# The one-hot compare of a DLRM tower: eight tensor_scalar become one tensor_tensor

## The chip, the cores and the metric

One core of one Trainium2 chip. The metric is the device time of one execution in microseconds; the figure of the kernel before is the median of three runs.

## The reference

For each of 2048 samples, 26 embedding rows of 128 numbers are fetched from 26 tables, put beside the dense row, and all 351 dot products of pairs are formed. They go, with the dense row, through a tower of three layers.

```python
e = jnp.stack([tbl_0[ids[:, 0]], ..., tbl_25[ids[:, 25]]], axis=1)
T = jnp.concatenate([r_dense[:, None, :], e], axis=1)          # 2048 x 27 x 128
Z = jnp.einsum('bnd,bmd->bnm', T, T)
z = Z[:, iu0, iu1]                                             # pairs above the diagonal
h = jnp.concatenate([z, r_dense], axis=1)                      # 351 + 128 = 479
h = jnp.maximum(h @ W_top1 + b_top1, 0.0)                      # 512
h = jnp.maximum(h @ W_top2 + b_top2, 0.0)                      # 256
y = h @ W_top3                                                 # 1
```

## The kernel before

The samples are worked in 16 tiles of 128, two tiles a unit, so 8 units u = 0 to 7; l is the tile within the unit. Of the 26 tables, 16 are fetched row by row by GpSimd's indirect DMA (L425), 16 gathers a tile, and each group of three or four is turned by TensorE (`turn`, L773) and copied into `T` by ScalarE (L625). The other ten tables have 1000 rows; they lie in SBUF as 125 partitions of 8 chunks, split into a high and a low part (`tab_hi`, `tab_lo`; VectorE L445 and L456, ScalarE L593), and are looked up by matmul: VectorE compares the ids, made relative to the partition (`ids_near`, f16), with the number of a chunk, and writes 1.0 or 0.0 into `hot`, 125 x 256 for each of 8 chunks (`compare`, L474). TensorE multiplies `tab_hi` and `tab_lo` of each chunk with it, 16 matmuls a look-up (`look`, L763). In unit 0 three tables that are not yet split are looked up whole (L754).

`hot` has two slots. `compare(u, at)`, for at = 0 to 9, waits until look-up at-2 is done (`hot_looked`) and releases look-up at (`hot_ready`). Each unit's look-ups go in the groups (0, 1), (2, 3), (4, 5), (6, 7), (8,), (9,); each group fills a bank of the ring `look_ps`.

When a tile's part of `T` is complete, `products` (L790) forms the dot products in four blocks b = 0 to 3, alternately in banks 0 and 1 of `gram_ps`; VectorE evicts each block to `gram` (`gram_out`, L497), and block b waits for the eviction of block b-2. The dots go to DRAM and come back in pair order; `layer1` (L810) and `layer2` (L820) of a unit follow one and two units later, and VectorE does the last layer (`y_out`, L507, L511). `dense_out` (L487) copies the dense rows out of `T`.

The order on each engine is written out by hand. On TensorE one turn of the loop over u is: turn, layer2 of unit u-2, products of the first tile, turn, look-ups 0 to 5 of unit u+1 with a turn in between, layer1 of unit u-1 with two turns, products of the second tile, two turns, look-ups 6 and 7, two turns, look-up 8, a turn, look-up 9. VectorE in the same turn: four evictions, compares 2 to 5 of unit u+1, `y_out` of unit u-2, compares 6 and 7, `dense_out`, four evictions, compares 8 and 9, compare 0 of unit u+2, `dense_out`, compare 1. At u = 0 three table splits (`lead`, `rest`) stand between compares 6 to 9 on VectorE.

At the start banks of `gram_ps` also serve to spread and turn the ids (L858, L869); `ids_t_ready` reaches 8 when ScalarE has read them all.

Of the kernel before, what the change touches and what calls it, by code (L numbers as in the profile page):

```python
# [10 lines left out]
ALU = mybir.AluOpType  # L11
ACT = mybir.ActivationFunctionType

P = 128
# [25 lines left out]
def pair_weight_pieces(nv, half, per_chunk):  # L40

    def triu(n, m):
        return n * nv - n * (n + 1) // 2 + m - n - 1

    pieces = []
    for m in range(nv - 1):
        pieces.append((triu(m, m + 1), min(half, nv - 1 - m), m // per_chunk, m % per_chunk * half, 1))
    for n in range(half):
        pieces.append((triu(n, nv - half + n), 1, (nv - 1) // per_chunk, (nv - 1) % per_chunk * half + n, 1))
        m = nv - half + n
        while m < nv - 1:
            cnt = min(nv - 1 - m, per_chunk - m % per_chunk)
            pieces.append((triu(n, m + 1), cnt, m // per_chunk, m % per_chunk * half + n + nv - m - 1, half - 1))
            m += cnt  # L60
    return pieces


def dlrm_tower(nc, r_dense, ids, tables, W1, b1, W2, b2, W3, out):
# [3 lines left out]
    NV = NT + 1  # L68
# [3 lines left out]
    UNITS = TILES // 2  # L72
    END = UNITS - 1
    Q = 2 * P
    NJ, NI = 4, P // 4
    F1C, F2C = F1 // P, F2 // P
    PC = -(-PAIRS // P)
    MC = NV // PC
    KP = MC * HALF
    K = ONEHOT  # L80
# [6 lines left out]
    NR = len(rounds)  # L87
    flat = [n for r in rounds for n in r]
    place = {n: i for i, n in enumerate(flat)}
    dense_round = [r for r in range(NR) if 0 in rounds[r]][0]  # L90
    V = tables[onehot[0]].shape[0]
    CH = 8
    VP = V // CH
    VP16 = VP // 16 * 16
    assert VP * CH == V and VP <= P and V <= 2048 and D == P and F1C == 4 and F2C == 2 and K % 2 == 0
    assert NV % 2 == 1 and MC * PC == NV and KP <= P and 18 * NV <= 512 and dense_round == NR - 1
    w1_pieces = pair_weight_pieces(NV, HALF, MC)
    STORED = 16 * NJ
    SHUFFLED = 16 * (PC + 1)
# [5 lines left out]
    with ExitStack() as ctx:  # L105
        def sb(name, shape, dt):
            return ctx.enter_context(nc.sbuf_tensor(name, shape, dt))

        def psum(name, shape, dt):
            return ctx.enter_context(nc.psum_tensor(name, shape, dt))  # L110

        def sem(name):
            return ctx.enter_context(nc.semaphore(name))
# [4 lines left out]
        hot = sb("hot", [P, 2, CH, Q], F32R)  # L118
# [13 lines left out]
        ids_near = sb("ids_near", [P, 2, K, Q], F16)  # L132
# [10 lines left out]
        def table_at(region, first):  # L143
            return region[:, first:first + CH * D].rearrange("p (c d) -> p c d", c=CH)
# [8 lines left out]
        look_ps = psum("look_ps", [P, RING, 512], F32)  # L153
        gram_ps = psum("gram_ps", [P, 2, 512], F32)
        mlp_ps = psum("mlp_ps", [P, 2, 2, Q], F32)
        top.append(table_at(mlp_ps[:].rearrange("p b f q -> p (b f q)"), 0))

        ids_first_landed = sem("ids_first_landed")
# [18 lines left out]
        ids_t_ready = sem("ids_t_ready")  # L177
# [5 lines left out]
        hot_ready = sem("hot_ready")  # L183
        hot_looked = sem("hot_looked")
        turned = sem("turned")
        look_free = sem("look_free")
        dense_ready = sem("dense_ready")
        gram_done = sem("gram_done")
        gram_free = sem("gram_free")
        l1_done = sem("l1_done")  # L190
# [10 lines left out]
        def second(u):  # L201
            return 1 + u % 2

        def T_tile(u, l):
            return T[:, l * second(u)]
# [4 lines left out]
        def looks(u):  # L210
            return LOOKS if u else LOOKS_FIRST
# [83 lines left out]
        def pieces(u, l):  # L295

            ends = [9, 18, 27, NI] if u == END and l == 1 else [6, 14, 23, NI]
            return list(zip([0] + ends, ends))
# [135 lines left out]
        def _(dve):  # L434
# [25 lines left out]
            def split(k):  # L460
                lead(k)
                rest(k)

            def compare(u, at):

                k = (looked if u else looked_first)[at]
                if u == 0:
                    dve.wait_ge(ids_relative, k // 2 * 2 + 2)
                else:
                    dve.wait_ge(ids_relative, K * (u + 1))  # L470
                if K * u + at >= 2:
                    dve.wait_ge(hot_looked, K * u + at - 1)
                for c in range(CH):
                    eq = nc.vector.tensor_scalar(hot[:VP, at % 2, c], ids_near[:VP, u % 2, k], float(c), None,  # L474
                                                 ALU.is_equal)
                eq.then_inc(hot_ready, 1)

            def dense_out(u, l):

                if u >= 2:  # L480
                    dve.wait_ge(l1_done, 2 * (u - 1))
                dve.wait_ge(look_free, use_of["turn", u, l, dense_round] + 1)
                if u == END:
                    dst = dense[:, u % 2, l * P:(l + 1) * P].rearrange("p (g s i) -> p g s i", g=2, s=2)
                else:
                    dst = dense[:, u % 2].rearrange("p (g s l i) -> p l g s i", g=2, s=2, l=2)[:, l]
                nc.vector.tensor_copy(dst, T_tile(u, l)[:, :, 0].rearrange("p (g i s) -> p g s i", g=2, s=2)  # L487
                                      ).then_inc(dense_ready, 1)
# [41 lines left out]
            nc.vector.tensor_copy(ids_hot_v[:, :, 3:], ids_all[:, :, onehot[3]:onehot[-1] + 1]).then_inc(ids_hot_ready, 1)  # L530

            compare(0, 0)
            split(looked_first[1])
            compare(0, 1)
            split(looked_first[3])
            compare(0, 2)
            compare(0, 3)
            split(looked_first[5])
# [3 lines left out]
            for at in range(6, K):  # L542
                if at > 6:
                    split(looked_first[at])
                compare(0, at)
            compare(1, 0)
            dense_out(0, 0)
            compare(1, 1)
# [189 lines left out]
        def _(pe):  # L738
# [37 lines left out]
            def products(u, l, b):  # L776

                t = 2 * u + l
                if b == 0:
                    pe.wait_ge(look_free, use_of["turn", u, l, NR - 1] + 1)  # L780
                    if l == 0:
                        pe.wait_ge(look_free, use_of["look", u, len(looks(u)) - 1] + 1)
                if BLOCKS * t + b >= 2:
                    pe.wait_ge(gram_free, BLOCKS * t + b - 1)
                src = T_tile(u, l).rearrange("p (g i s) n -> p g i (s n)", g=2, s=2)
                first, end = pieces(u, l)[b]
                for i in range(first, end):
                    for g in range(2):
                        at = (i - first) * 2 * NV
                        mm = pe.matmul(gram_ps[64 * g:64 * g + 2 * NV, b % 2, at:at + 2 * NV], src[:, g, i],  # L790
                                       src[:, g, i], start=True, stop=True)
                mm.then_inc(gram_done, 1)
# [82 lines left out]
            for t in range(2, TILES):  # L875
                g, at = (t // 2 - 1) // 2, (t - 2) % 4
# [14 lines left out]
            for u in range(END):  # L891
# [3 lines left out]
                for b in range(BLOCKS):  # L895
                    products(u, 0, b)
# [17 lines left out]
                for b in range(BLOCKS):  # L914
                    products(u, 1, b)
# [10 lines left out]
            for b in range(BLOCKS):  # L926
                products(END, 0, b)
# [42 lines left out]
```

## Time and profile before

| | |
|---|---|
| median of three runs | 363.33 us (361.75 to 363.51) |
| profiled execution | 363.29 us |
| its span | 361.5 us |
| TensorE busy | 341.9 us (95%) |
| VectorE busy | 225.5 us (62%) |
| GpSimd busy | 255.4 us (71%) |
| ScalarE busy | 173.2 us (48%) |

The span is the part of the execution that the trace covers; the time of an execution holds some 1.8 us more. PE is TensorE, PEld its weight load, DVE is VectorE, ACT ScalarE, POOL GpSimd. Matmuls are pipelined, so a busy PE is not PE at its peak.

### The profile page before, as it was taken

Reading aid. Unit: us, or ns where it says so; the run is one execution under the profiler, and the core shown is the slowest. Engines: PE = TensorE matmul, PEld = TensorE weight load, DVE = VectorE, ACT = ScalarE, POOL = GpSimd, SP = SyncE. Lnnn points to the kernel's source line nnn. Section 1 sums busy time; section 2 is a strip of 40 time slices with the busy share of each in tenths; the row PEclk is TensorE's granted clock in tenths of the full one; section 3 lists DMA queues with packets and bytes.
Section 4 is the critical chain, followed back from the end, with each engine's and each line's share of the span. In section 5 each row is a group of like instructions: output and inputs, shape, how many; then the busy total and the mean of one; then the engine's idle time right before and its main releaser. Section 6 shows DMA issues by size and latency. Waiting matters only on the chain.

```text
span 361.5 us, 9930 instructions
## 1 busy us (share of the span) xinstructions
PE 341.9 (95%) x4044; PEld 319.0 (88%) x4044; DVE 225.5 (62%) x815; ACT 173.2 (48%) x220; POOL 255.4 (71%) x263
## 2 busy tenths in 40 slices
PE   3998699679999999999999999999999999999997
PEld 1897699669989999999989999999989999898896
DVE  3889968886836568284936568274945569244131
ACT  4167736653367324861357423861347523562511
POOL 6777777777777777777777777777777777777000
PEclk9999999998999999999999999999999999999999
DMA  7997242354524621255224632255124522253330
GB/s 211 265 247 200 57 135 61 79 128 124 188 63 115 174 73 48 64 135 172 53 58 110 150 102 53 60 139 173 51 59 103 137 54 52 61 136 93 76 46 18
DMA packets 45878, 39.07 MB, mean 108 GB/s; under 512 B 32930, under 2 KB 39113, under 8 KB 45834
## 3 DMA queue, kind: packets, MB, share of 16 engines
q1 hardware_dynamic: 36014, 21.40, 22.2%
q0 software_dynamic: 8192, 16.79, 18.0%
q8 instruction: 32, 0.52, 0.6%
q10 hardware_dynamic: 1628, 0.25, 0.5%
q14 instruction: 12, 0.10, 0.1%
HBM read 32.40 MB, written 6.02 MB: 106 GB/s over the span
## 4 chain that ended last, share of the span: by engine, by line
PE 83%; DVE 8%; ACT 5%; issue 2%; DMA 1%; SPq 0%; DVEq 0%; ACTq 0%
PE look_ps L763 34%; PE gram_ps L790 15%; PE mlp_ps L810 13%; PE look_ps L773 7%; PE mlp_ps L820 7%; DVE hot L474 6%; PE look_ps L754 3%; ACT T L625 2%; ACT T L617 1%; DVE tab_lo L456 1%; PE look_ps L831 1%; PE look_ps L853 1%; ACT tab_hi L593 1%; DMA ids_all<-in_ids_dram 1%; ACT ids_near L602 1%
## 5 line engine op out<-in xcount | busy, mean ns | idle before, releaser
L425 POOL DMA_INDIRECT rows<-in_tbl_dram,ids_all x240 | 237.8, 991 | 73.1 <-issue 72.5
L474 DVE TENSOR_SCALAR hot<-ids_near 125x256 fp32r<-125x256 f16 x640 | 149.4, 305 | 43.4 <-PE look_ps L763 33.2
L763 PE MATMUL look_ps<-hot,tab_hi 125*128 125x256 f32 x616 | 154.4, 290 | 8.6 <-DVE hot L474 3.9
L763 PE MATMUL look_ps<-hot,tab_lo 125*128 125x256 f32 x616 | 150.3, 284 | 0.0
L763 PEld LDWEIGHTS look_ps<-hot,tab_hi 125*128 125x128 f32 x616 | 118.1, 192 | 12.0 <-ACT T L625 3.6
L763 PEld LDWEIGHTS look_ps<-hot,tab_lo 125*128 125x128 f32 x616 | 118.5, 192 | 0.1
L625 ACT COPY T<-look_ps 128x384 f32<-128x384 f32 (+1 forms) x80 | 84.2, 1101 | 54.8 <-PE look_ps L773 54.8
L617 ACT COPY T<-look_ps 128x512 f32<-128x512 f32 x32 | 38.5, 1204 | 80.7 <-PE look_ps L763 80.7
L497 DVE COPY gram<-gram_ps 128x486 f32<-128x486 f32 (+1 forms) x64 | 38.7, 607 | 38.5 <-PE gram_ps L790 38.1
L790 PEld LDWEIGHTS gram_ps<-T 128*54 128x54 f32 x2048 | 53.9, 131 | 7.9 <-issue 4.0
L790 PE MATMUL gram_ps<-T 128*54 128x54 f32 x2048 | 56.1, 215 | 2.7 <-DVE gram L497 1.9
L773 PE MATMUL look_ps<-ident,rows 128*128 128x128 f32 x272 | 41.4, 277 | 0.0
L810 PE MATMUL mlp_ps<-pairs,w 117*128 117x256 f32 x168 | 41.0, 379 | 0.0
L773 PEld LDWEIGHTS look_ps<-ident,rows 128*128 128x128 f32 x272 | 31.5, 141 | 2.4
L810 PEld LDWEIGHTS mlp_ps<-pairs,w 117*128 117x128 f32 x168 | 30.2, 190 | 3.3
L487 DVE COPY dense<-T 128x128 f32<-128x128 f32 x16 | 4.5, 284 | 36.8 <-ACT T L625 36.8
L640 ACT ACTIVATE h<-mlp_ps,bias 128x128 f32<-128x128 f32 x56 | 16.1, 377 | 20.9 <-PE mlp_ps L810 20.9
L820 PE MATMUL mlp_ps<-w,h 128*128 128x256 f32 x112 | 25.4, 380 | 0.0
L820 PEld LDWEIGHTS mlp_ps<-w,h 128*128 128x128 f32 x112 | 20.7, 190 | 2.6
L425 POOL DMA_INDIRECT rows<-in_tbl_dram,ids_first x16 | 16.9, 1054 | 5.9 <-issue 4.6
L602 ACT ACTIVATE ids_near<-ids_near,minus_row 125x2560 f16<-125x2560 f16 x7 | 17.0, 2435 | 0.0
L810 PE MATMUL mlp_ps<-dense,w 128*128 128x256 f32 x56 | 16.7, 379 | 0.0
(74 smaller groups left out, 141.6 us busy)
## 6 DMA issues: line engine op xcount, KB each, us to landing
dots<-gram SPq DMA_DIRECT2D x28, 182.2 KB
ids_near<-ids_rows SPq DMA_DIRECT2D x7, 640.0 KB
rows<-in_tbl_dram,ids_all POOLq DMA_INDIRECT x240
T<-in_tbl_dram SPq DMA_DIRECT2D x5, 448.0 KB
pairs<-dots SPq DMA_DIRECT2D x14, 117.0 KB
rows<-in_r_dense_dram SPq DMA_DIRECT2D x16, 64.0 KB, 1.9
gram<-in_tbl_dram SPq DMA_DIRECT2D x2, 448.0 KB
pairs<-dots SPq DMA_DIRECT2D x7, 104.0 KB
```

The costliest lines, as they stand in the source:

```text
L425: pool.indirect_dma_start(rows[:, t % 2, place[n], :], None, tables[n - 1], bass.IndirectOffsetOnAxis(ap=index[:, n - 1:n].bitcast(U32), a ...
L474: eq = nc.vector.tensor_scalar(hot[:VP, at % 2, c], ids_near[:VP, u % 2, k], float(c), None, ALU.is_equal)
L497: nc.vector.tensor_copy(gram[:, :, :, l * NI + first:l * NI + end], gram_ps[:, b % 2, 0:2 * (end - first) * NV] .rearrange("p (i s n) -> p ...
L602: nc.scalar.activation(ids_near[:VP, u % 2], ids_near[:VP, u % 2], ACT.Identity, bias=minus_row[:VP]).then_inc(ids_relative, K)
L617: nc.scalar.copy(T_unit(u)[:, :, :, n0:n1 + 1:n1 - n0].rearrange("p l q n -> p n l q"), src.rearrange("p (n l q) -> p n l q", n=2, l=2)).t ...
L625: nc.scalar.copy(T_tile(u, l)[:, :, n:n + cnt].rearrange("p q n -> p n q"), look_ps[:, bank_of(("turn", u, l, r)), 0:cnt * P].rearrange("p ...
L640: relu = nc.scalar.activation(by_sample[:, g], by_pair[:, g], ACT.Relu, bias=bias1[:, f:f + 1])
L763: mm = pe.matmul(dst, w[:VP, k, c], hot[:VP, slot, c], start=(c == 0 and half == 0), stop=(c == CH - 1 and half == 1))
L773: mm = pe.transpose(look_ps[:, bank, i * P:(i + 1) * P], rows[:, l, place[n], :], ident[:])
L790: mm = pe.matmul(gram_ps[64 * g:64 * g + 2 * NV, b % 2, at:at + 2 * NV], src[:, g, i], src[:, g, i], start=True, stop=True)
L810: mm = pe.matmul(mlp_ps[:, f * 2 // F1C, f % 2], w1[:kk, c, f * P:(f + 1) * P], rhs, start=(c == 0), stop=(c == PC))
L820: mm = pe.matmul(mlp_ps[:, 0, l], h1[:, c, l * P:(l + 1) * P], w2[:, c], start=(c == 0), stop=(c == F1C - 1))
```

## The change

From the second unit on, a compare is one `tensor_tensor` over all 8 chunks: its first input is the row of ids, read 8 times, its second the numbers 0 to 7, each read 256 times, from eight columns of bank 1 of `gram_ps` that no product uses. The eight numbers are written there once by eight memsets, ahead of the first compare of unit 1. Unit 0 keeps the eight instructions.

Since VectorE now reads bank 1 in a compare, TensorE may not write that bank meanwhile: block 1 of `products` waits until all compares that stand ahead of its eviction on VectorE are done (compares 0 and 1 of the next unit for the first tile, compares up to 7, or 6 at u = 0, for the second), and block 0 of the first tile waits for the memsets.

```diff
+        steps = gram_ps[:, 1, 500:500 + CH]
...
-                for c in range(CH):
-                    eq = nc.vector.tensor_scalar(hot[:VP, at % 2, c], ids_near[:VP, u % 2, k], float(c), None,
-                                                 ALU.is_equal)
+                if u == 0:
+                    for c in range(CH):
+                        eq = nc.vector.tensor_scalar(hot[:VP, at % 2, c], ids_near[:VP, 0, k], float(c), None,
+                                                     ALU.is_equal)
+                else:
+                    if u == 1 and at == 0:
+                        dve.wait_ge(steps_ready, CH)
+                    near = ids_near[:VP, u % 2, k:k + 1].to_broadcast([VP, CH, Q])
+                    eq = nc.vector.tensor_tensor(hot[:VP, at % 2], near, steps[:VP].rearrange(
+                        "p (c q) -> p c q", q=1).to_broadcast([VP, CH, Q]), ALU.is_equal)
                 eq.then_inc(hot_ready, 1)
...
+            dve.wait_ge(ids_t_ready, UNITS)
+            for c in range(CH):
+                nc.vector.memset(steps[:, c:c + 1], float(c)).then_inc(steps_ready, 1)
             compare(1, 0)
             dense_out(0, 0)
             compare(1, 1)
...
                 if BLOCKS * t + b >= 2:
                     pe.wait_ge(gram_free, BLOCKS * t + b - 1)
+                if t == 0 and b == 0:
+                    pe.wait_ge(steps_ready, CH)
+                if b == 1 and u < END:
+                    pe.wait_ge(hot_ready, K * (u + 1) + (2 if l == 0 else 7 if u == 0 else 8))
```

## Rows read from the trace of the kernel before

**Rows 1.** The page's first part: busy time, share of the span, instructions.
```profile
PE 341.9 (95%) x4044; PEld 319.0 (88%) x4044; DVE 225.5 (62%) x815; ACT 173.2 (48%) x220; POOL 255.4 (71%) x263
```

**Rows 2.** Stretches: bounds, length, busy time of PE, PEld, DVE, ACT, POOL, clock, DMA.
```profile
168.20:209.15 40.95, 40.73 (x499) 38.39 (x500) 25.39 (x95) 20.05 (x25) 31.20 (x33) 1.00 0.38 99
...
80.00:81.00 1.00, 1.00 (x7) 1.00 (x6) 0.42 (x3) 0.00 (x0) 0.69 (x2) 0.50 0.29 71
```

**Rows 3.** Waits: who waited for whom, us in total, times, longest.
```profile
DVE hot L474 <- PE look_ps L763: 33.2, 30, 2.2
...
PE look_ps L763 <- DVE hot L474: 3.9, 8, 1.3
```

**Rows 4.** VectorE by line and shape: count, busy us, mean ns, idle before.
```profile
L474 DVE TENSOR_SCALAR hot<-ids_near 125x256 fp32r<-125x256 f16 x640 | 149.4, 305 | 43.4 <-PE look_ps L763 33.2 <-issue 4.4 <-ACT ids_near L597 2.8
...
L456 DVE TENSOR_TENSOR tab_lo<-T,gram 125x256 fp32r<-125x256 f32 x20 | 7.2, 420 | 0.2
...
L507 DVE TENSOR_TENSOR mlp_ps<-mlp_ps,bias 128x512 f32<-128x512 f32 x7 | 4.8, 688 | 3.1 <-PE mlp_ps L820 3.1
...
L522 DVE MEMSET T<- 128x118 f32 x1 | 0.2, 157 | 0.8 <-PEq L960 0.8
```

**Rows 5.** VectorE in order of time, first half of unit 4: start, us, instructions.
```profile
170.80 3.74 DVE L474 TENSOR_SCALAR hot<-ids_near 125x256 fp32r<-125x256 f16 x16 [1.90 <-PE look_ps L763]
175.09 3.76 DVE L474 TENSOR_SCALAR hot<-ids_near 125x256 fp32r<-125x256 f16 x16 [0.55 <-PE look_ps L763]
...
180.22 3.66 DVE L474 TENSOR_SCALAR hot<-ids_near 125x256 fp32r<-125x256 f16 x16
```

**Rows 6.** TensorE in order of time, the same stretch.
```profile
172.83 0.36 PE L763 MATMUL look_ps<-hot,tab_hi 125*128 125x256 f32 x1 [0.22 <-DVE hot L474]
...
177.26 0.36 PE L763 MATMUL look_ps<-hot,tab_hi 125*128 125x256 f32 x1
...
181.17 1.03 PE L810 MATMUL mlp_ps<-pairs,w 117*128 117x256 f32 x4
```

**Rows 7.** All engines in order of time, second half of a unit.
```profile
154.24 3.74 DVE L474 TENSOR_SCALAR hot<-ids_near 125x256 fp32r<-125x256 f16 x16 [2.23 <-PE look_ps L763]
...
156.57 0.36 PE L763 MATMUL look_ps<-hot,tab_hi 125*128 125x256 f32 x1
...
158.82 0.36 PE L763 MATMUL look_ps<-hot,tab_hi 125*128 125x256 f32 x1
```

**Rows 8.** VectorE in order of time, end of the start.
```profile
40.09 3.67 DVE L474 TENSOR_SCALAR hot<-ids_near 125x256 fp32r<-125x256 f16 x16
```

**Rows 9.** The chain that ended last: start, us, what.
```profile
45.01 3.48 PE gram_ps L790 x128
...
78.70 2.80 PE look_ps L763 x16
...
161.31 3.46 PE mlp_ps L820 x16
```

**Rows 10.** VectorE in order of time, the loop's first turn.
```profile
61.49 1.80 DVE L474 TENSOR_SCALAR hot<-ids_near 125x256 fp32r<-125x256 f16 x8
...
68.88 1.97 DVE L474 TENSOR_SCALAR hot<-ids_near 125x256 fp32r<-125x256 f16 x8
...
72.10 1.86 DVE L474 TENSOR_SCALAR hot<-ids_near 125x256 fp32r<-125x256 f16 x8
...
75.01 1.69 DVE L474 TENSOR_SCALAR hot<-ids_near 125x256 fp32r<-125x256 f16 x8
77.14 1.42 DVE L456 TENSOR_TENSOR tab_lo<-h,mlp_ps 125x256 fp32r<-125x256 f32 x4 [0.44 <-ACT tab_hi L593]
...
81.59 1.94 DVE L474 TENSOR_SCALAR hot<-ids_near 125x256 fp32r<-125x256 f16 x8 [1.17 <-PE look_ps L763]
```

**Rows 11.** TensorE in order of time, the loop's first turn.
```profile
65.07 2.01 PE L790 MATMUL gram_ps<-T 128*54 128x54 f32 x72 [1.85 <-DVE gram L497]
...
78.70 0.35 PE L763 MATMUL look_ps<-hot,tab_hi 125*128 125x256 f32 x1 [2.15 <-DVE tab_lo L456]
```

More of the change, by code:

```diff
@@ L95, in dlrm_tower @@
     assert VP * CH == V and VP <= P and V <= 2048 and D == P and F1C == 4 and F2C == 2 and K % 2 == 0
-    assert NV % 2 == 1 and MC * PC == NV and KP <= P and 18 * NV <= 512 and dense_round == NR - 1
+    assert NV % 2 == 1 and MC * PC == NV and KP <= P and 18 * NV <= 500 and dense_round == NR - 1
     w1_pieces = pair_weight_pieces(NV, HALF, MC)
@@ L187, in dlrm_tower @@
         dense_ready = sem("dense_ready")
+        steps_ready = sem("steps_ready")
         gram_done = sem("gram_done")
```

## The prediction

> **What bounds the kernel now.** I read the page first, then stretches of the span, then the waits, then the engines in order of time. The engine totals [rows 1] name TensorE: 95% of the span is busy, VectorE has 62%. The stretches [rows 2] say the same of one unit in the middle: in 40.95 us TensorE is busy for 40.73, at full clock. So from the second unit on there is about 0.2 us a unit to gain, and any new wait of TensorE is paid in full. The waits [rows 3] show where compare and look-up meet. VectorE waits 33.2 us in total for look-ups, because `hot` has two slots and compare number n of a unit may start only when look-up n-2 is done; TensorE waits 3.9 us for compares, in 8 places. VectorE has spare time on the whole, then, and almost none while look-ups follow each other.
>
> I number the ten compares and look-ups of a unit 0 to 9, as `at` does. The first half of unit 4 shows how close it is. Compares 2 and 3 take 3.74 us together, 4 and 5 take 3.76 [rows 5], so 1.87 us each. Sixteen matmuls of a look-up take 1.92 us: look-ups 2 and 3 with the transposes behind them run from 172.83 to 177.26 [rows 6]. Look-up 2 starts 2.03 us after compare 2 does, and this 0.22 us is the only wait of TensorE there. Compare 2 ends at about 172.71, so a look-up starts 0.12 us after its compare. Compares 4 and 5 are each ready some 0.2 us before their look-ups need them.
>
> **The cost of one compare.** Removed: eight tensor_scalar of 256 elements, 305 ns each on the mean but about 0.23 us apart [rows 4, 5]. Added: one tensor_tensor of 2048 elements, one input in PSUM. No such shape is in the trace. Its nearest rows are tensor_tensor of 256 elements in SBUF, 420 ns, and of 512 elements with PSUM in and out, 688 ns [rows 4]. That is 1.047 ns an element and some 150 ns fixed, whether PSUM is in it or not; 2048 elements give 420 + 1792 x 1.047 = 2296 ns, say 2.29 us. Back to back it is less: four tensor_tensor in a row take 1.42 us [rows 10], 0.33 each, 0.08 less than one alone. So 2.29 us alone and 2.21 us in a row, against 1.9 and 1.87 now. The eight-fold fixed part that is saved (eight times about 0.1 us) is less than what is lost by halving the rate per element. The bounds: not below 1.87 us if the new instruction were no slower per element than the old, not above 8 x 0.42 = 3.36 us if all fixed parts stayed. I take 2.29, as two sizes lie on one line and the fixed part is paid once.
>
> By the Trainium skill ("VectorE: DVE Perf Modes", the section on the trn2 errata) a VectorE instruction from PSUM costs 120 cycles and one per element at rate 1, which is 2.26 us here as an estimate; the two rows above show no extra charge for PSUM. With 2.26 the sum below would be about 0.9 us smaller.
>
> **Steady units, first half (six times, u = 1 to 6).** On unit 4's times [rows 5, 6]: compare 2 starts at 170.80, ends at 173.09; its look-up starts 0.12 us later, at 173.21 instead of 172.83. Compare 3 follows at once and ends at 175.30. Look-up 3 starts at 175.42; it stood at about 174.82. That is 0.60 late, and the 0.52 us of transposes behind it start late by as much, so look-up 4 begins at 177.86, after compare 4 (177.51). Compare 5 ends at 179.72, look-up 5 starts at 179.84 instead of 179.18, and layer1 at 181.8 instead of 181.17 [rows 6]. So +0.63 us a unit. Behind compare 5 stands y_out, 1.4 us of VectorE between compare 5 and compare 6 [rows 5], for which layer1 waits: it ends near 181.2, still ahead of layer1. Compares 6 and 7 end near 185.7; the new wait of the second tile's block 1 on compare 7 comes some 4 us later and costs nothing. If that cover were gone, each late 0.1 us would be 0.1 us. 6 x 0.63 = 3.8 us.
>
> **Second half (six times).** Compare 8 starts at 154.24 and look-up 8 at 156.57, look-up 9 at 158.82 [rows 7]. With 2.29 + 0.12 look-up 8 moves to 156.65 and compare 9 ends at 158.74, in time for a look-up that is now due at 158.90. +0.1 us a unit, 0.6 us. Compare 1 of the next unit starts once look-up 9 is done; layer2, 3.46 us at 161.31 [rows 9], and block 0 stand between that and block 1, so the new wait costs nothing there. In front of the products of units 0 and 1 there is no layer2.
>
> **Start (once).** Compare 9 of unit 0 ends at 41.93 (half of the pair at 40.09) [rows 8]. Now eight memsets of one element each. The one memset of the trace takes 157 ns for 118 elements [rows 4]; in a row I take 0.08 less, as for tensor_tensor, so 0.7 us, and 0.1 for the wait on them; the bounds are nothing and 1.3 (eight times 0.157). Compare 0 of unit 1 then starts at 42.75 and ends at 45.0, the dense copy behind it at 45.2, compare 1 at 47.5. Products of the first tile begin at 45.01 and take 3.48 [rows 9]; block 0 is 6 of their 32 steps, so block 1 is due at 45.66. It now waits for compare 1 and starts at 47.6: +1.95 us. Block 0's own wait, on the memsets, is over by then. Before, only the eviction of block 0 stood behind compare 1, and it hid behind block 1.
>
> **First unit's loop (once).** Here VectorE also splits three tables and is itself the path. Compares 2 to 5 bring the same 0.6 to the lead of the first split. Compare 6 (61.49) then takes 2.21 instead of 1.72: 1.1 late when block 2 of the products is released. Compare 7 (68.88) takes 2.29 for 1.97: 1.4 late at its look-up. Compare 8 (72.10) and compare 9 (75.01) take 2.21 for 1.78 and 2.13 (it now uses up the 0.44 us for which VectorE waited in front of 77.14) [rows 10]. So the rest of the last split begins 1.87 late, and with it the look-up at 78.70 [rows 11]. Compare 1 of unit 2, at 81.59 [rows 10], then ends 1.87 + 0.35 late, and block 1 of the products waits for it: +0.47. Together +2.35 us.
>
> **The sum.** 1.95 + 2.35 + 3.8 + 0.6 = +8.7 us on the profiled execution, 363.29 us (span 361.5 and 1.79 around it), which lies 0.04 under the median of the runs: 372.0 us, 2.4% slower. Each 0.1 us more or less in a compare is worth about 3 us (0.4 in each of six units, 0.6 in the rest).
>
> **The rivals.**
> A, TensorE's clock falls more often. After a wait of 2.15 us at 78.70 [rows 11] the granted clock is 0.50 of full, 1.2 GHz, at 80 to 81 us [rows 2], and the look-up there takes 2.80 us [rows 9] instead of 1.93. With the products behind it this is some 1.5 us. The new wait at 45.7 is 1.9 us long and those near 63 and 70 grow; one or two falls more would give 373.5 to 376. Against it: the wait of 1.85 us in front of 65.07 [rows 11] was not followed by one.
> B, the other side, faster: the new instruction handles two elements at a time, as tensor_scalar does. A compare is then 1.07 + 0.15 = 1.22 us. The 0.22 us a unit vanishes (1.3 us), and compares 6 and 7 of the first loop give back 0.6 and 0.7 [rows 10]: 360.7 us. It decides from about 1.7 us a compare downwards; above that the memsets and the first wait outweigh it (at 1.87 they alone would cost 1.2). Against it: both tensor_tensor rows run at about one element a cycle.
> C, no change: the gathers of GpSimd hold the unit, not TensorE, and the compare is hidden. GpSimd is busy for 71% of the span [rows 1], more than VectorE. If the old compares slow the gathers and the new do not, the 0.22 us comes back in seven units and all longer compares are hidden: 361.8 us. Against it: no row shows TensorE waiting for gathered rows. The Trainium skill ("SBUF — State Buffer", who interferes with whom) has such a rule: a VectorE instruction in a two-port mode locks GpSimd out, one with at most one SBUF input does not. By it the gathers would quicken; no row of before tells it.
> D, the broadcast operands run at under one element a cycle, up to the 3.36 us bound: +1.07 us a compare is over 30 us in all, above 400 us. Nothing speaks for it but that no row has such an operand.
>
> **How the numbers follow.** Forecast 0.74, A 0.13, B 0.05, C 0.04, D 0.04. A compare 0.1 us off gives 369 to 375; one clock fall less takes off 1.5 us, one more adds it: 367.5 to 376.5. That leaves out B, C, D and the end of A, under 2 in 10. A measurement of this kernel tells about 0.5%, 1.8 us, from no change: slower is the forecast, A, D and no part of C; same is C and a little of the forecast's lower edge; faster is B and what C may bring beyond.
>
> **What would show it.** Right: one compare row of 2.2 to 2.3 us, 70 of them; TensorE waits for compares at look-ups 2, 3 and 5 of each unit, the unit's period 41.7 us; block 1 of the first products about 2 us late; the first unit's loop 2 to 2.5 us longer. Wrong: a compare of 1.9 us or less, which leaves the period at 40.95; a period that grows although compares are 2.2 us long would have to show another wait, such as the one of block 1 in the steady units; or a clock under 1.00 in stretches that had it.

## The result and the profile after

The changed kernel takes 372.45 us (median of 8 runs, 372.06 to 373.07), the kernel before 362.82 us (8 runs, 361.75 to 363.51): a ratio of 1.027 (1.0254 to 1.0286), slower. The forecast was 372.0 us in a range of 367.5 to 376.5. The profiled execution of after took 372.58 us, with a span of 370.7; before it was 363.29 and 361.5. So there are 9.2 us of span to account for.

The page's first part, of after, answers to [rows 1]:
```profile
PE 345.3 (93%) x4044; PEld 319.4 (86%) x4044; DVE 251.5 (68%) x333; ACT 172.8 (47%) x220; POOL 247.5 (67%) x263
```
VectorE has 482 instructions fewer and is busy 26 us longer. GpSimd, which the change doesn't touch, is busy 8 us less.

VectorE by line and shape, with count, busy us, mean ns and idle time before:
```profile
L485 DVE TENSOR_TENSOR hot<-ids_near,gram_ps 125x2048 fp32r<-125x2048 f16 x70 | 157.6, 2283 | 31.0 <-PE look_ps L778 30.8 <-DVE gram_ps L560 0.2
...
L518 DVE TENSOR_TENSOR mlp_ps<-mlp_ps,bias 128x512 f32<-128x512 f32 x7 | 4.8, 693 | 3.1 <-PE mlp_ps L840 3.1
```
The new compare takes 2.283 us; from the rows of 256 and 512 elements [rows 4] 2.29 had been worked out. The broadcast operands cost nothing extra.

VectorE in order of time, first half of a steady unit, against [rows 5] (start, us, instructions, the wait ahead of them):
```profile
176.26 4.48 DVE L485 TENSOR_TENSOR hot<-ids_near,gram_ps 125x2048 fp32r<-125x2048 f16 x2 [1.90 <-PE look_ps L778]
180.94 4.49 DVE L485 TENSOR_TENSOR hot<-ids_near,gram_ps 125x2048 fp32r<-125x2048 f16 x2 [0.20 <-PE look_ps L778]
```
and TensorE in the same stretch, against [rows 6]:
```profile
178.69 0.36 PE L778 MATMUL look_ps<-hot,tab_hi 125*128 125x256 f32 x1 [0.63 <-DVE hot L485]
...
180.80 0.39 PE L778 MATMUL look_ps<-hot,tab_hi 125*128 125x256 f32 x1
...
183.38 0.35 PE L778 MATMUL look_ps<-hot,tab_hi 125*128 125x256 f32 x1
...
185.48 0.39 PE L778 MATMUL look_ps<-hot,tab_hi 125*128 125x256 f32 x1
...
187.50 0.81 PE L830 MATMUL mlp_ps<-pairs,w 117*128 117x256 f32 x3
```
From the start of compare 2 to layer1 it is now 187.50 - 176.26 = 11.24 us; before, 181.17 - 170.80 = 10.37. That is +0.87 a unit. Look-up 2 starts 2.43 us after compare 2 (before: 2.03), look-up 3 at 4.54, look-up 4 at 7.12, look-up 5 at 9.22.

A stretch of one unit, against [rows 2] (length, busy time of PE, PEld, DVE, ACT, POOL, clock, DMA):
```profile
173.65:215.57 41.92, 41.29 (x499) 38.50 (x500) 29.09 (x25) 19.97 (x25) 31.64 (x34) 1.00 0.38 101
```
A unit grew from 40.95 to 41.92 us at full clock. TensorE counts as busy for 41.29 of it with the same 499 instructions, so only part of the 0.97 us shows as idle time. The row at 180.80 tells why: the matmul ahead of it starts at 180.55 and is recorded with 0.28 us, while matmuls of a look-up follow each other 0.12 apart. The wait of 0.13 us lies under that overlap, and so it does at 185.48.

For the whole span I cut both executions where TensorE starts the transposes behind the first tile's products, in units 0, 1 and 7. Before:
```profile
48.42 0.66 PE L773 MATMUL look_ps<-ident,rows 128*128 128x128 f32 x4
...
86.15 0.66 PE L773 MATMUL look_ps<-ident,rows 128*128 128x128 f32 x4
...
332.02 0.66 PE L773 MATMUL look_ps<-ident,rows 128*128 128x128 f32 x4
```
After:
```profile
48.65 0.66 PE L788 MATMUL look_ps<-ident,rows 128*128 128x128 f32 x4
...
89.73 0.66 PE L788 MATMUL look_ps<-ident,rows 128*128 128x128 f32 x4
...
341.28 0.66 PE L788 MATMUL look_ps<-ident,rows 128*128 128x128 f32 x4
```
Start +0.23; first unit's loop 41.08 against 37.73, +3.35; six steady units 251.55 against 245.87, +5.68; rest -0.06. Together +9.2. The forecast had 1.95, 2.35 and 4.4.

### The profile page after: what moved, and what is told of

The parts are those of the page before. It is cut to its first block, busy times and chain, and to the rows that moved or that the text cites. A ratio compares the mean times of both kernels' runs of the same rounds, so it can differ in the third digit from the quotient of the medians.

```text
span 370.7 us, 9461 instructions
## 1 busy us (share of the span) xinstructions
PE 345.3 (93%) x4044; PEld 319.4 (86%) x4044; DVE 251.5 (68%) x333; ACT 172.8 (47%) x220; POOL 247.5 (67%) x263
## 4 chain that ended last, share of the span: by engine, by line
PE 81%; DVE 14%; issue 3%; ACT 1%; DMA 1%; DVEq 0%; SPq 0%; ACTq 0%
PE look_ps L778 34%; PE gram_ps L810 14%; PE mlp_ps L830 13%; PE look_ps L788 7%; DVE hot L485 7%; PE mlp_ps L840 7%; DVE hot L479 3%; PE look_ps L769 2%; DVE tab_lo L460 2%; PE look_ps L851 1%; PE look_ps L873 1%; DMA ids_all<-in_ids_dram 1%; ACT T L640 1%; DVE mlp_ps L449 1%; DVE gram L449 1%
## 5 line engine op out<-in xcount | busy, mean ns | idle before, releaser
L429 POOL DMA_INDIRECT rows<-in_tbl_dram,ids_all x240 | 229.1, 955 | 73.2 <-issue 71.3
L485 DVE TENSOR_TENSOR hot<-ids_near,gram_ps 125x2048 fp32r<-125x2048 f16 x70 | 157.6, 2283 | 31.0 <-PE look_ps L778 30.8
L778 PE MATMUL look_ps<-hot,tab_hi 125*128 125x256 f32 x616 | 157.2, 293 | 12.2 <-DVE hot L485 5.1
L778 PE MATMUL look_ps<-hot,tab_lo 125*128 125x256 f32 x616 | 151.3, 284 | 0.0
L778 PEld LDWEIGHTS look_ps<-hot,tab_hi 125*128 125x128 f32 x616 | 118.4, 192 | 18.8 <-issue 9.2
L778 PEld LDWEIGHTS look_ps<-hot,tab_lo 125*128 125x128 f32 x616 | 118.7, 193 | 0.1
L479 DVE TENSOR_SCALAR hot<-ids_near 125x256 fp32r<-125x256 f16 x80 | 18.8, 304 | 3.9 <-ACT ids_near L612 2.8
```

The source lines that it names most:

```text
L429: pool.indirect_dma_start(rows[:, t % 2, place[n], :], None, tables[n - 1], bass.IndirectOffsetOnAxis(ap=index[:, n - 1:n].bitcast(U32), a ...
L485: eq = nc.vector.tensor_tensor(hot[:VP, at % 2], near, steps[:VP].rearrange("p (c q) -> p c q", q=1).to_broadcast([VP, CH, Q]), ALU.is_equal)
L778: mm = pe.matmul(dst, w[:VP, k, c], hot[:VP, slot, c], start=(c == 0 and half == 0), stop=(c == CH - 1 and half == 1))
```

## The experiments

Two theories stood at first. The first: each compare is 0.4 us longer, a look-up starts that much later, and the memsets and new waits of TensorE cost only in the first products. The rival: the new waits between VectorE and TensorE, which the place in PSUM brings, are what costs. Later a third question came up: whether the length of a compare or its hand-over in one piece is what TensorE feels.

### 1. The waits alone

```diff
-                if u == 0:
-                    ...
-                    eq = nc.vector.tensor_tensor(hot[:VP, at % 2], near, steps[:VP].rearrange(...
+                for c in range(CH):
+                    eq = nc.vector.tensor_scalar(hot[:VP, at % 2, c], ids_near[:VP, u % 2, k], float(c), None,
+                                                 ALU.is_equal)
```
Memsets and TensorE's new waits stay; the compares are the old ones.

> The eight tensor_scalar are back in every unit; the memsets and the new waits of TensorE stay. If the longer compare is the cause, only the waits are left: the memsets put compare 1 of unit 1 some 0.4 us later, so that block 1 of the first products waits 0.8 us, another 0.1 us in the first loop, none in the steady units, whose period stays at 40.95 us: 363.3 to 364.0 us. If the new waits of block 1 are the cause: about 372 us, with a period of 41.9 us.

Measured: 363.47 us against 361.85, ratio 1.0029 (1.0006 to 1.0052). By the ratio, which is not that of the two medians, the waits and memsets cost about 1 us. None of it lies in the steady units: there the period is 40.97 us, as before (40.98 on the mean of six units). In the profiled execution the 1.0 us lies in the first unit's loop, 38.73 us against 37.73, and 0.85 of it is one look-up that took 3.65 us instead of 2.80 at the lower clock (see the first unit's loop further down), so the waits' own part may be less. The rival falls.

### 2. The numbers in SBUF, no new waits

```diff
+        steps = sb("steps", [P, CH], F32)
-        steps = gram_ps[:, 1, 500:500 + CH]
...
-                if t == 0 and b == 0:
-                    pe.wait_ge(steps_ready, CH)
-                if b == 1 and u < END:
-                    pe.wait_ge(hot_ready, K * (u + 1) + (2 if l == 0 else 7 if u == 0 else 8))
```

> One tensor_tensor a compare, the numbers 0 to 7 in SBUF, and so no new wait of TensorE at all. If the longer compare is the cause: period 41.9 us as in the changed kernel, about 0.4 us less at the start and 0.5 us less in the first loop, 371.0 to 372.0 us. If the waits of block 1 are the cause: 363 to 364 us. If a second input in SBUF sets VectorE and GpSimd against each other, the compare's row is longer than 2.28 us or the gathers' longer than 0.95 us, and each 0.1 us on a compare adds about 3 us to that.

Measured: 438.02 us, ratio 1.208 (1.2039 to 1.212). The costliest groups, and below them the chain that ended last by engine and the longest waits of TensorE:
```profile
L429 POOL DMA_INDIRECT rows<-in_tbl_dram,ids_all x240 | 315.1, 1313 | 73.2 <-issue 71.9
L485 DVE TENSOR_TENSOR hot<-ids_near,steps 125x2048 fp32r<-125x2048 f16 x70 | 158.0, 2288 | 81.5 <-PE look_ps L778 81.3
```
```profile
POOL 49%; PE 25%; issue 13%; DVE 7%; DMA 3%; ACT 1%; SPq 0%; DVEq 0%; ACTq 0%
```
```profile
PE look_ps L788 <- DMA rows<-in_tbl_dram,ids_all: 48.1, 23, 5.5
```
The compare itself is the same, 2288 ns with SBUF and 2283 with PSUM. What is longer is GpSimd's gather: 1.313 us on the mean, against 0.955 in after:
```profile
L429 POOL DMA_INDIRECT rows<-in_tbl_dram,ids_all x240 | 229.1, 955 | 73.2 <-issue 71.3
```
In order of time in this experiment, first GpSimd, then VectorE:
```profile
200.71 0.94 POOL L429 DMA_INDIRECT rows<-in_tbl_dram,ids_all  x1 [0.30 <-issue]
201.95 2.73 POOL L429 DMA_INDIRECT rows<-in_tbl_dram,ids_all  x1 [0.30 <-issue]
204.99 1.90 POOL L429 DMA_INDIRECT rows<-in_tbl_dram,ids_all  x1 [0.30 <-issue]
```
```profile
201.57 4.49 DVE L485 TENSOR_TENSOR hot<-ids_near,steps 125x2048 fp32r<-125x2048 f16 x2 [1.91 <-PE look_ps L778]
```
A gather with no compare beside it takes 0.94 us; the one that begins at 201.95, inside a compare, takes 2.73, and the next 1.90. The Trainium skill ("SBUF — State Buffer", "Who interferes with whom") says that a VectorE instruction with two inputs in SBUF contends with a GpSimd instruction that reads SBUF, and that one with at most one such input, outside the two-port modes, does not; these rows agree, 2.73 us against 0.94. A unit takes 51.9 us on the mean of six, and 32 gathers of 1.313 us with 0.30 between them come to 51.6: the gathers set the time here. So this run can't tell longer compares from waits, which it was built for; experiment 1 does. And the place in PSUM, with the 1 us of waits that it brings, is what keeps this change from a loss of a fifth.

### 3. The new compare from the third unit on

```diff
-                if u == 0:
+                if u <= 1:
...
-                    if u == 1 and at == 0:
+                    if u == 2 and at == 0:
...
-                if b == 1 and u < END:
+                if b == 1 and 0 < u < END:
```

> The compares of unit 1 are eight tensor_scalar again; tensor_tensor from unit 2 on. If the sum has the right parts, the start costs no more than 0.4 us (the memsets), the first loop some 0.5 us (block 1 waits for compare 1 of unit 2), and the six steady loops 5.7 us: 369.0 to 369.8 us. If start and first loop cost nothing in the changed kernel either: 372 us.

Measured: 369.5 us, ratio 1.0183 (1.016 to 1.0207), as expected in the sum. Against the 1.027 of after, 0.0087 of 362 us, some 3.2 us, lie in the compares of unit 1, that is in the start and the first unit's loop; the other 6.6 us stay. The start and the first loop had 0.23 + 3.35 us in the spans, so the two ways of cutting agree roughly. The parts were not all as expected: in the profiled execution the steady units bring 5.74 us, but the first loop 1.43 for the 0.5 expected, 0.8 of it the same look-up (3.60 us), and the start is 1.0 us shorter than before.

### 4. Compares 2 to 5 left as they were

```diff
-                if u == 0:
+                if u == 0 or 2 <= at <= 5:
```

> Compares 2 to 5 of every unit are eight tensor_scalar; 0, 1 and 6 to 9 are tensor_tensor. If the steady loss arises only where six look-ups follow each other, the period falls from 41.92 to about 41.05 us (0.1 us of the second half is left), with start and first loop as in the changed kernel less 0.6 us: 366.5 to 368.0 us. If every longer compare costs alike, six tenths of the steady 5.7 us stay: about 370 us, period 41.5 us.

Measured: 365.61 us, ratio 1.0086 (1.0066 to 1.0106), a little under the expectation. The four compares of the first half carry about two thirds of the loss (0.027 - 0.0086 = 0.0184, 6.7 us). The steady period is 40.94 us: compares 0, 1 and 6 to 9 with the new instruction cost nothing, not even the 0.1 us a unit that had been forecast for compare 8.

### 5. The hand-over in halves

```diff
-                    dve.wait_ge(hot_looked, K * u + at - 1)
+                    dve.wait_ge(half_looked, K * u + at - 1)
...
+                    for c in (0, half):
+                        if c:
+                            eq.then_inc(half_ready, 1)
+                            dve.wait_ge(hot_looked, K * u + at - 1)
+                        eq = nc.vector.tensor_tensor(hot[:VP, at % 2, c:c + half], near, steps[:VP, c:c + half]...
...
-                    pe.wait_ge(hot_ready, look_count(u, k))
+                    pe.wait_ge(half_ready, look_count(u, k))
...
+                            if c == CH // 2:
+                                mm.then_inc(half_looked, 1)
+                                pe.wait_ge(hot_ready, look_count(u, k))
```
A compare is two tensor_tensor of four chunks each; in unit 0 the halves are four tensor_scalar each. The look-up starts when the first four chunks are compared, and the first half of compare n+2 when the first half of look-up n is done.

> The changed kernel with the hand-over in halves: a compare is two tensor_tensor of four chunks, a look-up starts when the first half is written, and the first half of a compare starts when the first eight matmuls of the look-up two before are done. If the steady loss is the hand-over of whole compares through two slots, look-ups 2 to 5 no longer wait although the compares last as long as before (two of 1.2 us): period 40.7 to 41.0 us, and with start and first loop still late 364.5 to 367 us. If the longer compare costs TensorE by itself, however it is handed over: 372 us or more.

Measured: 362.4 us against 362.44, ratio 0.9988 (0.9972 to 1.0005), better than expected: on the whole the loss is gone. That is a sum of two: in the profiled execution the first unit's loop is still 2.93 us longer than before (40.66 against 37.73), and the six steady units together are 2.93 us shorter (242.94 against 245.87). VectorE by line and shape, and in order of time in a steady unit:
```profile
L496 DVE TENSOR_TENSOR hot<-ids_near,gram_ps 125x1024 fp32r<-125x1024 f16 x140 | 161.4, 1215 | 14.5 <-PE look_ps L795 14.2 <-DVE gram_ps L571 0.2
```
```profile
170.96 9.14 DVE L496 TENSOR_TENSOR hot<-ids_near,gram_ps 125x1024 fp32r<-125x1024 f16 x8 [0.94 <-PE look_ps L795]
```
Four compares now run through in 9.14 us, 2.285 each, no shorter than in after. They start earlier, though, and don't wait for one another's look-ups. The period is 40.51 us, 0.47 less than before, at compares that are 0.4 us longer. That is more than the 0.2 us a unit that the prediction saw to gain. It had read the idle time of 0.22 us at look-up 2; but before, the last matmul of look-up 1 starts at 172.33,
```profile
172.33 0.28 PE L763 MATMUL look_ps<-hot,tab_lo 125*128 125x256 f32 x1
```
and look-up 2 at 172.83 [rows 6], 0.50 us later where 0.12 is usual. So TensorE lost 0.38 us there, most of the 0.47, part of it under a matmul still recorded as busy; in experiment 5 it has no such gap. Which of the two new hand-overs does it, `half_ready` or `half_looked`, was not separated.

### 6. The same hand-over on the kernel before

The edit of experiment 5 on the eight tensor_scalar of before: `half_ready` is released after the fourth of them.

> The kernel before with the same hand-over in halves: after four of the eight tensor_scalar. If TensorE's only steady wait is the 0.22 us at look-up 2, it goes: period 40.75 us, six times 0.2 us and something in the first loop, where TensorE waits for compares 7 and 9: 359 to 361.5 us on a chip where the kernel before takes 362. If the wait only moves elsewhere: no change.

Measured: 362.64 us, ratio 0.9993 (0.9971 to 1.0015). Expected was a gain, and there is none that can be told. The profiled execution, 361.55 us, is one of the shorter ones; its six steady units take 40.37, 41.36, 40.35, 40.70, 40.35 and 41.31 us, 40.74 on the mean, as forecast. The chain that ended last by engine, and the gathers:
```profile
POOL 67%; issue 21%; PE 9%; DMA 2%; ACT 0%; DVE 0%; DVEq 0%
...
L427 POOL DMA_INDIRECT rows<-in_tbl_dram,ids_all x240 | 237.8, 991 | 73.1 <-issue 72.8
```
and a row of TensorE:
```profile
159.74 0.55 PE L785 MATMUL look_ps<-ident,rows 128*128 128x128 f32 x3 [0.79 <-DMA rows<-in_tbl_dram,ids_all]
```
Now GpSimd's gathers hold the end, and in the two units of 41.3 us TensorE waits for gathered rows, which no row of before showed. One gather takes 0.991 us beside the tensor_scalar, 0.953 beside the tensor_tensor with PSUM (experiment 5), 240 of them 238 and 229 us. GpSimd's busy share of 71% before hides how near this limit was. Its gathers follow each other through the whole kernel with 0.30 us between them, and the last of them ends, at 335.24, only 4.1 us ahead of the last transposes that need gathered rows:
```profile
334.30 0.94 POOL L425 DMA_INDIRECT rows<-in_tbl_dram,ids_all  x1 [0.30 <-issue]
```
```profile
339.34 0.49 PE L773 MATMUL look_ps<-ident,rows 128*128 128x128 f32 x3
```
In after the lead is 21.5 us (327.14 and 348.59), in experiment 5 12.0, and here 1.7. So this theory of mine, that the hand-over would be worth the same time on the old compare, falls: the two limits stood close together in the kernel before, and both have to go. That the longer executions of this run lose by the same waits is not shown, as only the one was profiled.

### 7. Two instructions, handed over whole

```diff
+                    for c in (0, half):
+                        eq = nc.vector.tensor_tensor(hot[:VP, at % 2, c:c + half], near, steps[:VP, c:c + half]...
```

> The changed kernel with each compare as two tensor_tensor of 1024 elements, handed over whole. One compare then has two fixed parts, 0.08 us more in a row. If the length of a compare sets the time at about 3 us for 0.1 us, this is 2 to 3 us slower than the changed kernel, some 374 us; if its length does not matter beyond the first 0.4 us, the same time as the changed kernel, 372 us.

Measured: 375.03 us, ratio 1.0344 (1.0324 to 1.0365), about as expected. The row of 1024 elements takes 1215 ns, as in experiment 5; a compare of two such takes 2.35 us alone where one instruction takes 2.29, and the steady period 42.2 us instead of 41.92. So the gain of experiment 5 is the hand-over, not the split.

### 8. Halves from the third unit on

Experiment 5 with the conditions of experiment 3: units 0 and 1 keep the tensor_scalar.

> Hand-over in halves, the eight tensor_scalar in units 0 and 1, tensor_tensor from unit 2 on. If in the kernel before TensorE and the gathers of GpSimd stand close together, the tensor_scalar that slow the gathers are kept only where VectorE is short of time, and the steady units run at the 40.52 us of the halved tensor_tensor: the first loop about 3 us shorter than with tensor_tensor there, 359 to 360.5 us on a chip where the kernel before takes 362.4. If the clock or the gathers take it back in the first loop: 361.5 to 362.5 us.

Measured: 357.79 us (357.07 to 358.6) against 362.23, ratio 0.987 (0.9845 to 0.9896): 1.3% faster than the kernel before, and 3.9% than the change. The first page part and the chain by engine:
```profile
PE 338.5 (95%) x4044; PEld 317.4 (89%) x4044; DVE 251.2 (70%) x463; ACT 173.2 (49%) x220; POOL 249.4 (70%) x263
...
PE 83%; DVE 11%; issue 2%; DMA 2%; ACT 1%; SPq 1%; DVEq 0%
```
The period is again 40.51 us, and the first loop, 37.34 us against 37.73, loses nothing, as there VectorE, which also splits the tables, keeps its shorter compares. The time lies under the 359 to 360.5 us expected. Of the 4.7 us by which this span is shorter than that of before, 2.9 lie in the steady units, 0.4 in the first loop and 1.4 in the start; the start differs by as much between executions, so its part is not shown to be the edit's. A third slot of `hot`, which would loosen the same tie in another way, was not tried.

## Why the prediction held, and where it did not

**The bound and the mechanism held.** TensorE sets the time, a compare of 2.29 us alone and 2.2 in a row starts its look-up later, and this shows in TensorE's time in full. Experiments 4, 5 and 7 show it from three sides: old compares 2 to 5 take away two thirds of the loss, compares that are longer still (two fixed parts) cost more, and a hand-over that hides the length makes the steady units shorter than before. Experiment 1 shows that the waits and memsets cost about 1 us (0.2 to 1.9 by its interval). What the reading of the bound lacked is that GpSimd came close behind TensorE (experiment 6), and that TensorE lost 0.38 us at look-up 2 and not 0.22.

**Steady units, first half: mis-sized, +0.63 forecast, +0.87 measured.** Look-up 2 starts 2.43 us after its compare (2.41 forecast), look-up 3 at 4.54 (4.62), look-up 4 at 7.12 (7.06): up to there the working stands. The step that failed is "Compare 5 ends at 179.72, look-up 5 starts at 179.84", 9.04 us after compare 2, where 9.22 was measured. It took compares 4 and 5 to follow compare 3 at once. But compare 4 needs the slot of look-up 2, and the row of after has the wait, [0.20 <-PE look_ps L778], in front of 180.94. It could be read beforehand: before, look-up 2 starts at 172.83 [rows 6] and compare 4 at 175.09 [rows 5], 2.26 us later; on the 173.21 of the forecast that is 175.47, 0.17 behind the 175.30 at which compare 3 was to end. By the matmuls' 1.92 us alone, 175.13, there is no wait; by the 2.26 from start to release there is. With it, the term would have been 0.8.

**Steady units, second half: small, its cause not settled.** +0.1 a unit was forecast, and the periods leave 0.97 - 0.87 = 0.1 for it; experiment 4, with new compares 6 to 9, shows none, and no row of after has TensorE waiting for compare 8 or 9 in a steady unit. The forecast for block 1, that its new wait costs nothing in steady units, holds by experiment 1 and by after itself:
```profile
PE gram_ps L810 <- DVE hot L485: 3.0, 3, 1.2
```
These three waits stand at 45.88, 64.68 and 86.98 us, all ahead of the steady units.

**Start: over-sized, +1.95 forecast, 1.03 measured.** Rows of after, VectorE then TensorE:
```profile
40.80 0.12 DVE L560 MEMSET gram_ps<- 128x1 f32 x8
41.16 2.29 DVE L485 TENSOR_TENSOR hot<-ids_near,gram_ps 125x2048 fp32r<-125x2048 f16 x1 [0.24 <-DVE gram_ps L560]
```
```profile
44.20 0.81 PE L810 MATMUL gram_ps<-T 128*54 128x54 f32 x24 [0.47 <-ACT T L628]
45.88 2.83 PE L810 MATMUL gram_ps<-T 128*54 128x54 f32 x104 [0.87 <-DVE hot L485]
```
The eight memsets and the wait on them take 0.36 us, where 0.8 was forecast from a memset of 118 elements, a row far too long for one element. That is half of the 0.9 by which the term is off; 0.3 more is that compare 9 ended 1.13 us earlier than before (40.80 for 41.93) and the products began only 0.81 earlier. The products run from 44.20 to the end of the second row, 48.71, 4.51 us instead of 3.48 [rows 9], with TensorE's wait for compare 1 in the middle. Another 0.8 us of the forecast isn't there because in this execution the work ahead of the products was done earlier (44.20 for 45.01); experiment 1 has its products at 44.23 too, and in the profiles of before, after and experiments 1 to 4 and 7 they begin between 43.78 and 45.24, so I don't put it down to the new compare.

**First unit's loop: under-sized, +2.35 forecast, +3.35 measured.** The lateness was right: the last look-up starts at 80.79 against 78.70, which less the 0.23 of the start is 1.86 (1.87 forecast). What follows it wasn't. The step that failed is that this look-up keeps the 2.80 us of [rows 9] and is only moved: TensorE's clock made it longer. The chain of after has
```profile
80.79 3.67 PE look_ps L778 x16
84.55 2.30 DVE hot L485
86.98 2.82 PE gram_ps L810 x104
```
where before the look-up took 2.80 [rows 9]. The stretches of one microsecond (the clock is the third number from the end), before, beside the one at 80 in [rows 2]:
```profile
79.00:80.00 1.00, 1.00 (x11) 1.00 (x10) 1.00 (x6) 0.00 (x0) 0.69 (x2) 0.95 0.47 118
...
81.00:82.00 1.00, 1.00 (x6) 0.72 (x4) 0.41 (x2) 0.48 (x1) 0.90 (x1) 0.50 0.28 71
82.00:83.00 1.00, 0.84 (x17) 0.75 (x18) 1.00 (x7) 1.00 (x2) 0.79 (x1) 0.50 0.68 169
83.00:84.00 1.00, 1.00 (x40) 1.00 (x39) 0.88 (x4) 0.10 (x1) 0.69 (x2) 0.84 0.46 152
```
and after:
```profile
80.00:81.00 1.00, 0.21 (x1) 0.24 (x2) 1.00 (x3) 0.00 (x0) 0.79 (x1) 0.88 0.79 172
81.00:82.00 1.00, 1.00 (x6) 1.00 (x7) 1.00 (x1) 0.00 (x0) 0.69 (x2) 0.50 0.57 126
82.00:83.00 1.00, 1.00 (x6) 1.00 (x6) 1.00 (x2) 0.00 (x0) 0.69 (x2) 0.50 0.09 25
83.00:84.00 1.00, 1.00 (x7) 1.00 (x6) 0.03 (x1) 0.00 (x0) 0.70 (x2) 0.50 0.45 95
84.00:85.00 1.00, 0.77 (x6) 0.53 (x5) 0.45 (x1) 0.52 (x2) 0.91 (x1) 0.91 0.62 158
```
Summed up, 1.2 GHz was granted for some 3.4 us in either: before 0.1 + 3 + 0.32, from about 79.9, after 0.24 + 3 + 0.18, from about 80.8. Before, the look-up had run at full clock for 1.2 us by then, and a part of the fall lay over the wait behind it; after, the fall began with the look-up and covered it whole. That is +0.87 us, with no fall more and none longer. It is not shown to be the new compare's doing: in experiments 1 and 3 the fall also covers that look-up (3.65 and 3.60 us), and the profiles of 4 and 8 have none there, 8 after a wait of 2.43 us. What places it was not settled. The rest (0.6; 0.47 was forecast) is the wait of block 1 for compare 1 of unit 2:
```profile
85.24 0.81 PE L810 MATMUL gram_ps<-T 128*54 128x54 f32 x24 [0.47 <-ACT T L628]
86.98 2.82 PE L810 MATMUL gram_ps<-T 128*54 128x54 f32 x104 [0.93 <-DVE hot L485]
```
It is 0.93 us long, but the products themselves take 0.81 + 2.82 = 3.63 us where the chain of before has 3.97, a part of them at the lower clock:
```profile
82.28 3.97 PE gram_ps L790 x128
```
Rival A had the clock as the danger, but counted falls; what counted was which work lay under the one that was there.

**The rivals.** B is out: 2.283 us lies on the line through the rows of 256 and 512 elements [rows 4], which gives 2.296, and not at the 1.22 of two elements at a time. D is out for the same reason. C is half true, which is the surprise: the gathers did become faster (0.991 to 0.955 us), as the rule cited there from the Trainium skill ("SBUF — State Buffer", "Who interferes with whom") had it. In the change this can't show, as TensorE is held by later compares; experiments 5 and 6 show it once the compares' length is hidden. Its weak point was to think that the time would follow the gathers while a longer compare stood in TensorE's path.

The total came out within 0.5 us of the forecast because a start that was too dear by 0.9 us (and 0.8 more in the execution) stood against a first loop too cheap by 1.0 and steady units too cheap by 1.3. That they cancel is luck; the size of the compare and the way in which it reaches TensorE are not.

## What to carry to other kernels

Where an instruction gives its result to the bounding engine in one piece, its length is latency of that engine, and fewer, larger instructions at a lower rate per element can lose even though the engine that runs them has time to spare; in the steady units, handing over in halves hid 0.4 us a compare completely. A busy share does not tell how near an engine is to setting the time: GpSimd, with 71%, was 4.1 us ahead of its user at the end. Take the time from an engine's start to the release that the other engine sees (2.26 us here) from the trace, and not the sum of its instructions (1.92). Ahead of putting an operand in SBUF rather than PSUM, look at which other engine reads SBUF at that time.

## What the runs showed of the hardware

- A tensor_tensor with both inputs in SBUF lengthened GpSimd's gathers from 0.955 to 1.313 us on the mean, single ones from 0.94 to 2.73, with no change in its own length (2288 against 2283 ns).
- Eight memsets of one column to PSUM came to 0.36 us with the wait on them.
- Eight tensor_scalar a compare, with one SBUF input each, left the gathers at 0.991 us, one tensor_tensor with PSUM at 0.955.
